# All four engines' step lists rewritten in a one-core transformer layer with attention, state-space mixing and experts

## The diff under test

The four lists are replaced; the steps themselves, their number and their instructions stay. In the first 150 us: VectorE plays `rms.1`, `tokens.0`, `oT.1`, `parts.1` and `copies.1` ahead of `evacuate.0`, `angles.2`, `turns.2`, `products.1` and all that follows of the convolution kernel; TensorE plays `pack` and `PV.0` elsewhere among the score fills, `taps.0` behind `PV.1`, and `qT.1.*` and `PV.3` elsewhere; ScalarE plays `exp.0.0` and `exp.0.1` among the scores of pairs 1 and 2, and the later `turns` and `powers` behind more of batch 0; GpSimd plays `rope.1.*` after `mask.0.3` and before `exponents.1`. Later, `rows.q` of TensorE and `x_norm.2`, `tokens.8`, `place.0`, `h_norm.3` of VectorE stand at other places. The expert units keep their order among themselves, with slightly other places of the `blkT`, `weigh`, `pairs` and `out_begin` steps between them. The heads of the lists:

```diff
--- before
+++ after
 PE_ORDER = steps("""
-    xT.0 qkv.0 fold1 fold2 fold3 fold4 vectors qT.0.0 qT.0.1 qT.0.2 qT.0.3 qT.0.4 qT.0.5 s.0.0.0 s.0.0.1 s.0.0.2
-    s.0.0.3 s.0.0.4 s.0.0.5 s.0.1.0 s.0.1.1 s.0.1.2 s.0.1.3 s.0.1.4 s.0.1.5 s.0.2.0 s.0.2.1 s.0.2.2 s.0.2.3 pack
-    s.0.2.4 s.0.2.5 s.0.3.0 PV.0 s.0.3.1 s.0.3.2 xT.1 s.0.3.3 s.0.3.4 s.0.3.5 qkv.1 taps.0 s.0.4.0 PV.1 s.0.4.1
-    s.0.4.2 s.0.4.3 s.0.4.4 s.0.4.5 s.0.5.0 s.0.5.1 s.0.5.2 s.0.5.3 s.0.5.4 s.0.5.5 s.0.6.0 s.0.6.1 s.0.6.2 s.0.6.3
-    s.0.6.4 taps.1 s.0.6.5 PV.2 s.0.7.0 s.0.7.1 s.0.7.2 s.0.7.3 s.0.7.4 s.0.7.5 taps.2 rows.0 rows.1 qT.1.0 qT.1.1
-    qT.1.2 qT.1.3 qT.1.4 qT.1.5 PV.3 s.1.0.0 s.1.0.1 s.1.0.2 s.1.0.3 s.1.0.4 s.1.0.5 s.1.1.0 s.1.1.1 s.1.1.2 s.1.1.3
-    s.1.1.4 rows.2 s.1.1.5 rows.3 s.1.2.0 s.1.2.1 taps.3 yT.0 proj.0 s.1.2.2 s.1.2.3 s.1.2.4 s.1.2.5 PV.4 s.1.3.0
-    s.1.3.1 x1T.0 s.1.3.2 s.1.3.3 s.1.3.4 xT.2 rows.4 s.1.3.5 qkv.2 kernel.0 s.1.4.0 kernel.1 kernel.2 s.1.4.1
-    cross.0 s.1.4.2 s.1.4.3 kernel.3 s.1.4.4 s.1.4.5 PV.5 s.1.5.0 s.1.5.1 kernel.4 s.1.5.2 s.1.5.3 kernel.5 s.1.5.4
-    s.1.5.5 kernel.6 kernel.7 s.1.6.0 rows.5 attnT.0 s.1.6.1 s.1.6.2 PV.6 s.1.6.3 s.1.6.4 film.0.0 s.1.6.5 s.1.7.0
-    film.0.1 s.1.7.1 s.1.7.2 film.0.2 film.0.3 s.1.7.3 s.1.7.4 s.1.7.5 qT.2.0 qT.2.1 dft.0.0 dft.0.1 dft.0.2 qT.2.2
-    dft.0.3 qT.2.3 qT.2.4 dft.0.4 dft.0.5 s.2.0.0 s.2.0.1 dft.0.6 dft.0.7 s.2.0.2 s.2.0.3 PV.7 s.2.0.4 s.2.0.5 rows.6
-    s.2.1.0 s.2.1.1 conv.0.0 rows.7 s.2.1.2 s.2.1.3 conv.0.1 yT.1 conv.0.2 proj.1 s.2.1.4 s.2.1.5 conv.0.3 conv.0.4
-    conv.0.5 conv.0.6 s.2.2.0 s.2.2.1 conv.0.7 s.2.2.2 x1T.1 s.2.2.3 s.2.2.4 cross.1 s.2.2.5 PV.8 s.2.3.0 s.2.3.1
-    s.2.3.2 xT.3 s.2.3.3 s.2.3.4 s.2.3.5 qT.2.5 attnT.1 qkv.3 hT.0 s.2.4.0 rows.8 up.0.0 s.2.4.1 up.0.1 up.0.2 up.0.3
-    PV.9 film.1.0 s.2.4.2 s.2.4.3 film.1.1 film.1.2 s.2.4.4 s.2.4.5 film.1.3 s.2.5.0 down.0.0 s.2.5.1 down.0.1
...
+    xT.0 qkv.0 fold1 fold2 fold3 fold4 vectors qT.0.0 qT.0.1 qT.0.2 qT.0.3 qT.0.4 s.0.0.0 s.0.0.1 s.0.0.2 s.0.0.3
+    s.0.0.4 s.0.0.5 s.0.1.0 pack s.0.1.1 s.0.1.2 s.0.1.3 s.0.1.4 s.0.1.5 s.0.2.0 s.0.2.1 s.0.2.2 s.0.2.3 s.0.2.4
+    s.0.2.5 qT.0.5 PV.0 s.0.3.0 s.0.3.1 s.0.3.2 xT.1 s.0.3.3 s.0.3.4 s.0.3.5 qkv.1 s.0.4.0 s.0.4.1 s.0.4.2 s.0.4.3
+    s.0.4.4 s.0.4.5 s.0.5.0 rows.0 s.0.5.1 PV.1 s.0.5.2 s.0.5.3 taps.0 s.0.5.4 s.0.5.5 s.0.6.0 s.0.6.1 s.0.6.2
+    s.0.6.3 s.0.6.4 s.0.6.5 s.0.7.0 PV.2 s.0.7.1 s.0.7.2 s.0.7.3 s.0.7.4 qT.1.0 qT.1.1 qT.1.2 taps.1 s.0.7.5 qT.1.3
+    qT.1.4 rows.1 s.1.0.0 s.1.0.1 s.1.0.2 s.1.0.3 s.1.0.4 s.1.0.5 s.1.1.0 taps.2 PV.3 rows.2 s.1.1.1 s.1.1.2 s.1.1.3
+    s.1.1.4 s.1.1.5 qT.1.5 rows.3 taps.3 yT.0 proj.0 s.1.2.0 s.1.2.1 s.1.2.2 s.1.2.3 s.1.2.4 PV.4 s.1.2.5 s.1.3.0
+    s.1.3.1 s.1.3.2 s.1.3.3 s.1.3.4 x1T.0 xT.2 cross.0 kernel.0 kernel.1 s.1.3.5 qkv.2 kernel.2 s.1.4.0 kernel.3
+    kernel.4 attnT.0 s.1.4.1 s.1.4.2 s.1.4.3 s.1.4.4 rows.4 s.1.4.5 kernel.5 kernel.6 kernel.7 PV.5 s.1.5.0 s.1.5.1
+    film.0.0 s.1.5.2 s.1.5.3 film.0.1 s.1.5.4 s.1.5.5 s.1.6.0 s.1.6.1 film.0.2 rows.5 film.0.3 s.1.6.2 s.1.6.3
+    s.1.6.4 PV.6 s.1.6.5 s.1.7.0 s.1.7.1 s.1.7.2 s.1.7.3 dft.0.0 rows.6 dft.0.1 dft.0.2 s.1.7.4 s.1.7.5 dft.0.3
+    dft.0.4 dft.0.5 qT.2.0 qT.2.1 dft.0.6 dft.0.7 qT.2.2 qT.2.3 qT.2.4 PV.7 conv.0.0 rows.7 qT.2.5 yT.1 s.2.0.0
+    s.2.0.1 s.2.0.2 proj.1 s.2.0.3 s.2.0.4 conv.0.1 s.2.0.5 s.2.1.0 s.2.1.1 s.2.1.2 s.2.1.3 s.2.1.4 s.2.1.5 s.2.2.0
+    conv.0.2 conv.0.3 conv.0.4 conv.0.5 s.2.2.1 conv.0.6 conv.0.7 s.2.2.2 x1T.1 cross.1 s.2.2.3 s.2.2.4 s.2.2.5
+    s.2.3.0 s.2.3.1 PV.8 s.2.3.2 xT.3 s.2.3.3 s.2.3.4 attnT.1 s.2.3.5 qkv.3 s.2.4.0 s.2.4.1 s.2.4.2 hT.0 up.0.0
+    up.0.1 s.2.4.3 s.2.4.4 up.0.2 s.2.4.5 s.2.5.0 up.0.3 PV.9 s.2.5.1 down.0.0 down.0.1 down.0.2 down.0.3 s.2.5.2
...
 ACT_ORDER = steps("""
-    s.0.1.0 s.0.1.1 s.0.1.2 s.0.1.3 s.0.1.4 s.0.1.5 s.0.2.0 s.0.2.1 s.0.2.2 s.0.2.3 s.0.2.4 s.0.2.5 exp.0.0 exp.0.1
-    exp.0.2 turns.0 powers.0 s.0.3.0 s.0.3.1 s.0.3.2 xT.1 s.0.3.3 s.0.3.4 s.0.3.5 exp.0.3 qkv.1 turns.1 powers.1
-    s.0.4.0 s.0.4.1 s.0.4.2 s.0.4.3 s.0.4.4 s.0.4.5 s.0.5.0 s.0.5.1 s.0.5.2 s.0.5.3 s.0.5.4 exp.0.4 s.0.5.5 s.0.6.0
-    s.0.6.1 s.0.6.2 exp.0.5 s.0.6.3 s.0.6.4 turns.2 s.0.6.5 s.0.7.0 s.0.7.1 s.0.7.2 powers.2 s.0.7.3 s.0.7.4 exp.0.6
-    s.0.7.5 exp.0.7 turns.3 qT.1.0 qT.1.2 qT.1.4 powers.3 s.1.0.0 s.1.0.1 s.1.0.2 s.1.0.3 s.1.0.4 s.1.0.5 s.1.1.0
-    s.1.1.1 s.1.1.2 s.1.1.3 s.1.1.4 s.1.1.5 exp.1.0 s.1.2.0 exp.1.1 s.1.2.1 s.1.2.2 s.1.2.3 s.1.2.4 s.1.2.5 exp.1.2
-    s.1.3.0 s.1.3.1 s.1.3.2 s.1.3.3 s.1.3.4 xT.2 s.1.3.5 qkv.2 exp.1.3 x1T.0 s.1.4.0 s.1.4.1 s.1.4.2 s.1.4.3 s.1.4.4
-    s.1.4.5 exp.1.4 s.1.5.0 s.1.5.1 cross_exp.0 s.1.5.2 s.1.5.3 s.1.5.4 s.1.5.5 exp.1.5 s.1.6.0 s.1.6.1 s.1.6.2
-    attnT.0 s.1.6.3 s.1.6.4 s.1.6.5 s.1.7.0 exp.1.6 s.1.7.1 s.1.7.2 s.1.7.3 s.1.7.4 s.1.7.5 exp.1.7 qT.2.0 qT.2.2
...
+    s.0.1.0 exp.0.0 s.0.1.1 s.0.1.2 s.0.1.3 s.0.1.4 s.0.1.5 exp.0.1 s.0.2.0 s.0.2.1 s.0.2.2 s.0.2.3 s.0.2.4 turns.0
+    s.0.2.5 powers.0 s.0.3.0 s.0.3.1 s.0.3.2 xT.1 s.0.3.3 s.0.3.4 s.0.3.5 qkv.1 s.0.4.0 s.0.4.1 s.0.4.2 exp.0.2
+    s.0.4.3 s.0.4.4 exp.0.3 s.0.4.5 s.0.5.0 s.0.5.1 s.0.5.2 s.0.5.3 exp.0.4 s.0.5.4 s.0.5.5 s.0.6.0 exp.0.5 s.0.6.1
+    s.0.6.2 s.0.6.3 s.0.6.4 s.0.6.5 turns.1 s.0.7.0 s.0.7.1 s.0.7.2 s.0.7.3 powers.1 qT.1.0 s.0.7.4 exp.0.6 qT.1.2
+    turns.2 powers.2 s.0.7.5 exp.0.7 qT.1.4 s.1.0.0 s.1.0.1 s.1.0.2 s.1.0.3 s.1.0.4 turns.3 powers.3 s.1.0.5 s.1.1.0
+    s.1.1.1 s.1.1.2 s.1.1.3 s.1.1.4 exp.1.0 s.1.1.5 exp.1.1 s.1.2.0 s.1.2.1 s.1.2.2 s.1.2.3 s.1.2.4 s.1.2.5 s.1.3.0
+    s.1.3.1 s.1.3.2 s.1.3.3 s.1.3.4 x1T.0 xT.2 exp.1.2 s.1.3.5 cross_exp.0 qkv.2 exp.1.3 s.1.4.0 s.1.4.1 s.1.4.2
+    s.1.4.3 s.1.4.4 s.1.4.5 exp.1.4 attnT.0 s.1.5.0 s.1.5.1 s.1.5.2 s.1.5.3 s.1.5.4 s.1.5.5 exp.1.5 s.1.6.0 s.1.6.1
+    s.1.6.2 s.1.6.3 s.1.6.4 s.1.6.5 s.1.7.0 s.1.7.1 s.1.7.2 exp.1.6 s.1.7.3 s.1.7.4 s.1.7.5 exp.1.7 qT.2.0 qT.2.2
...
 POOL_ORDER = steps("""
-    mask.0.0 mask.0.1 exponents.0 exponents.1 mask.0.2 mask.0.3 mask.0.4 mask.0.5 exponents.2 rope.1.0 rope.1.1
-    rope.1.2 exponents.3 trash_rows.1 mask.0.6 mask.0.7 mask.1.0 mask.1.1 root root mask.1.2 mask.1.3 xn.0 rope.2.0
-    rope.2.1 rope.2.2 mask.1.4 mask.1.5 mask.1.6 mask.1.7 trash_rows.2 mask.2.0 root mask.2.1 root shape_out.0 root
-    h.0 mask.2.2 mask.2.3 xn.1 rope.3.0 rope.3.1 rope.3.2 mask.2.4 root mask.2.5 ff_norm.0 root mask.2.6 mask.2.7
-    root mask.3.0 mask.3.1 root shape_out.1 root copies.0 h.1 xn.2 mask.3.2 mask.3.3 mask.3.4 mask.3.5 root ff_norm.1
...
+    mask.0.0 mask.0.1 exponents.0 mask.0.2 mask.0.3 rope.1.0 rope.1.1 rope.1.2 mask.0.4 mask.0.5 exponents.1
+    exponents.2 mask.0.6 mask.0.7 exponents.3 mask.1.0 mask.1.1 root root mask.1.2 mask.1.3 trash_rows.1 rope.2.0
+    rope.2.1 xn.0 mask.1.4 mask.1.5 rope.2.2 mask.1.6 mask.1.7 trash_rows.2 root root mask.2.0 mask.2.1 shape_out.0
+    xn.1 root h.0 mask.2.2 mask.2.3 rope.3.0 rope.3.1 rope.3.2 mask.2.4 mask.2.5 root ff_norm.0 mask.2.6 mask.2.7
+    root mask.3.0 mask.3.1 shape_out.1 root root mask.3.2 mask.3.3 h.1 root xn.2 mask.3.4 mask.3.5 copies.0 root
...
 DVE_ORDER = steps("""
-    steps squares.0 rms.0 rope.0 parts.0 copies.0 vf.0 qT.0.1 vf.1 v.0 qT.0.3 qT.0.5 states pack angles.0 turns.0
-    oT.0 products.0 vf.2 vf.3 amounts.0 angles.1 turns.1 angles.2 turns.2 squares.1 evacuate.0 vectors products.1
-    amounts.1 rms.1 oT.1 angles.3 turns.3 evacuate.1 products.2 amounts.2 parts.1 tokens.0 copies.1 qT.1.1 qT.1.3
-    oT.2 tokens.1 qT.1.5 products.3 oT.3 amounts.3 tokens.2 evacuate.2 tokens.3 v.1 evacuate.3 yT.0 proj.0 x1.0
-    x_norm.0 oT.4 xn.0 first_tap squares.2 rms.2 tokens.4 cross.0 soften.0 oT.5 parts.2 spectra copies.2 film.0.0
-    film.0.1 oT.6 film.0.2 film.0.3 modulate.0 tokens.5 qT.2.1 qT.2.3 spectrum.0 oT.7 tokens.6 tokens.7 yT.1 v.2
-    proj.1 x1.1 x_norm.1 shape_out.0 xn.1 cross.1 h_norm.0 soften.1 h.0 oT.8 qT.2.5 hT.0 squares.3 tokens.8 rms.3
-    film.1.0 film.1.1 film.1.2 oT.9 film.1.3 modulate.1 parts.3 ffT.0 copies.3 ff_norm.0 oT.10 x2_norm.0 tokens.9
-    tokens.10 x2.0 qT.3.1 qT.3.3 spectrum.1 oT.11 gates.0 tokens.11 yT.2 route.0 proj.2 weights.0 v.3 place.0 qT.3.5
...
+    steps squares.0 rms.0 rope.0 parts.0 v.0 copies.0 vectors vf.0 qT.0.1 vf.1 qT.0.3 states pack angles.0 turns.0
+    qT.0.5 products.0 oT.0 amounts.0 angles.1 turns.1 squares.1 rms.1 vf.2 tokens.0 vf.3 oT.1 parts.1 copies.1
+    evacuate.0 angles.2 turns.2 products.1 amounts.1 qT.1.1 qT.1.3 angles.3 turns.3 products.2 amounts.2 oT.2
+    evacuate.1 products.3 tokens.1 v.1 amounts.3 oT.3 tokens.2 tokens.3 evacuate.2 evacuate.3 yT.0 qT.1.5 proj.0 x1.0
+    x_norm.0 first_tap xn.0 oT.4 cross.0 soften.0 squares.2 rms.2 spectra tokens.4 oT.5 film.0.0 film.0.1 tokens.5
+    film.0.2 film.0.3 modulate.0 oT.6 parts.2 copies.2 tokens.6 qT.2.1 spectrum.0 qT.2.3 oT.7 tokens.7 qT.2.5 yT.1
+    proj.1 x1.1 v.2 x_norm.1 xn.1 shape_out.0 cross.1 h_norm.0 soften.1 h.0 hT.0 oT.8 squares.3 rms.3 film.1.0
```

(50 more changed lines are left out.)

74 lines of the change are left out of this document (34 added, 40 removed).

## The computation

```python
# attention: 16 heads of 8, 4 key/value heads, RMS norm and rope on q and k, causal, capped scores
scores = jnp.tanh(jnp.einsum('bqhd,bkhd->bhqk', q, k) / np.sqrt(8) / 50) * 50
y = softmax(where(causal, scores, -inf)) @ v @ w_o
# text/vision mixing: cross attention gives c_t; FiLM, S4D (long convolution by FFT), FiLM, MLP
x = layernorm(x_text) * (1 + mod_gate * scale_in) + mod_gate * shift_in     # scale, shift from c_t
K = 2 * einsum('dn,dnl->dl', dC, exp(dtA[:, :, None] * arange(L))).real     # the convolution kernel
y = irfft(rfft(x) * rfft(K)) + x * D_skip
y = y * (1 + mod_gate * scale_out) + mod_gate * shift_out
xt = x_text + y;  xt = layernorm(xt + gelu(layernorm(xt) @ W1 + b1) @ W2 + b2)
# experts: 2 shared, 8 routed, the top 2 of each token
moe = shared.mean(0) + einsum('te,etd->td', w, y_experts)
```

## Where the time went without the edit

| | before |
|---|---|
| median of 3 launches | 583.14 us (579.77 to 583.29) |
| the profiled execution | 577.98 us, span 576.1 us |
| TensorE busy | 446.4 us, 77% |
| VectorE busy | 353.4 us, 61% |
| ScalarE busy | 328.7 us, 57% |
| GpSimd busy | 256.1 us, 44% |
| mean granted TensorE clock | 0.896 |
| chain that ended last | VectorE 30%, TensorE 27%, GpSimd 16%, issue 13%, ScalarE 9%, DMA 4% |

### Profiler output for the unedited kernel

One profiled execution on the slowest core, in us unless ns is written; L12 is line 12 of the kernel. 1 busy time (PEld: TensorE's weight loads), 2 busy tenths in 40 slices (PEclk: granted clock), 3 DMA queues, 4 the chain that ended last, 5 costly groups with the idle time before them and its releaser, 6 DMA issues.

```text
span 576.1 us, 9657 instructions
## 1 busy us (share of the span) xinstructions
PE 446.4 (77%) x3361; PEld 316.5 (55%) x3361; DVE 353.4 (61%) x983; ACT 328.7 (57%) x567; POOL 256.1 (44%) x306
## 2 busy tenths in 40 slices
...
GB/s 93 264 180 154 8 76 3 0 1 116 16 2 74 20 0 2 1 2 1 1 1 1 74 2 0 51 180 172 82 234 229 172 56 168 266 199 240 292 107 36
DMA packets 39919, 51.53 MB, mean 89 GB/s; under 512 B 8768, under 2 KB 29024, under 8 KB 39872
## 3 DMA queue, kind: packets, MB, share of 16 engines
...
## 4 chain that ended last, share of the span: by engine, by line
DVE 30%; PE 27%; POOL 16%; issue 13%; ACT 9%; DMA 4%; POOLq 0%; SPq 0%; DVEq 0%; ACTq 0%
POOL expert_rows L1302 5%; PE ring_s L957 3%; PE bank_d L865 3%; DMA token_pairs<-y_blk,x_blk 3%; ACT probs L1082 3%; POOL token_pairs L1311 3%; PE ring_s L760 2%; POOL rstd L1188 2%; DVE stats L1502 2%; PE bank_o L775 2%; PE ring_s L747 2%; PE bank_o L987 2%; DVE fa L1514 2%; PE bank_m L641 2%; PE ring_u L852 1%
## 5 line engine op out<-in xcount | busy, mean ns | idle before, releaser
L1082 ACT ACTIVATE probs<-ring_s 128x512 f32<-128x512 f32 (+1 forms) x192 | 92.1, 523 | 32.6 <-PE ring_s L760 30.8
L1254 POOL TENSOR_SCALAR_AFFINE_SELECT probs<-probs 128x256 f32<-128x256 f32 (+1 forms) x96 | 53.0, 584 | 105.7 <-ACT probs L1088 105.7
L760 PE MATMUL ring_s<-qT,kT 128*128 128x512 bf16 (+3 forms) x256 | 66.2, 332 | 26.7 <-ACT probs L1082 21.9
L1135 ACT ACTIVATE g_ring<-ring_s,w_blk 128x128 f32<-128x128 f32 x184 | 52.4, 368 | 55.7 <-PE ring_s L957 55.7
L1088 ACT ACTIVATE probs<-probs 128x2560 f32<-128x2560 f32 x32 | 74.4, 2336 | 1.4
L1188 POOL TENSOR_TENSOR rstd<-var_eps,neg_half 128x4 f32<-128x4 f32 x24 | 25.1, 1045 | 102.8 <-DVE var_eps L1507 102.8
L1311 POOL DMA_INDIRECT token_pairs<-y_blk,x_blk x46 | 44.9, 975 | 39.1 <-DVE y_blk L1838 31.0
L775 PE MATMUL bank_o<-probs,vv 128*32 128x128 f32 (+3 forms) x512 | 44.2, 493 | 21.0 <-POOL probs L1254 21.0
L957 PE MATMUL ring_s<-xT_blk,w_blk 128*128 128x128 f32 x368 | 51.0, 283 | 7.8 <-DVE xT_blk L1831 4.5
L760 PEld LDWEIGHTS ring_s<-qT,kT 128*128 128x128 bf16 x256 | 21.6, 101 | 63.0 <-ACT probs L1082 49.8
L957 PEld LDWEIGHTS ring_s<-xT_blk,w_blk 128*128 128x128 f32 x368 | 46.4, 197 | 10.1 <-issue 7.0
...
## 6 DMA issues: line engine op xcount, KB each, us to landing
...
```

The source lines that it names most:

```text
L760: last = mm(bank[:, c:c + w], kT[:, r, p // 2, P * j:P * (j + 1)], qT[:, p, P * j:SEQ], start=True, stop=True)
L1082: f(probs[:, pair % PAIRS_HELD, BASE[n]:BASE[n] + WIDTH[n]], ring_s[k % 2][:, 0:WIDTH[n]], ACT.Tanh, scale=1.0 / (CAP * float(np.sqrt(np.f ...
L1135: last = f(g_ring[:, s % RING, P * n:P * (n + 1)], ring_s[s % 2][:, P * n:P * (n + 1)], ACT.Gelu, bias=w_blk[:, k % SLOTS, HID + n:HID + n ...
L1254: last = g.affine_select(out=v, in_=v, compare_op=ALU.is_ge, fill=0.0, base=0, pattern=[[0, v.shape[1]], [1, P]], channel_multiplier=-1)
```

## Timing with the edit

Change in run time: -3.8%.

| | before | after |
|---|---|---|
| median of 10 launches | 583.22 us | 562.59 us |
| ratio, after to before | | 0.9619, 95% interval 0.9576 to 0.9661 |
| the profiled execution's span | 576.1 us | 563.3 us |
| TensorE busy | 446.4 us | 451.4 us |
| VectorE busy, 983 instructions in both | 353.4 us | 330.3 us |

The kernel is faster by 20.6 us between the medians, 3.5%, and by 3.8%, some 22 us, by the ratio. The profiled executions lie 12.8 us apart, since the one of before is among its quicker launches (577.98 us against a median of 583.22) and the one of after (565.09 us) is slower than all ten that the median of 562.59 is taken from. So the size of the gain is taken from the launches, and the traces are read for where and how.

What follows compares the result with a forecast made beforehand. It held that time moves only where an engine waits behind work that something else needs sooner, before 150 us on VectorE's chain. 583 - 11 (front) + 3 (later waits) - 1 (clock) = 574 us, range 564 to 584.

Steps and rivals of the forecast that it cites:

- the front gain: Before 150 us: batch 1's preparation no longer waits on VectorE behind the convolution kernel's pieces; cap about 14 us, 11 taken.
- 23 us of VectorE's work that leaves the way: Before 150 us: about 23 us of VectorE's convolution kernel work no longer delays batch 1; not all of it gained.
- The front term: Before 150 us: 11 us taken off for batch 1's earlier preparation, under a cap of about 14 us.
- The later term: Behind the front: TensorE's later work gives some gain back, 3 us deducted for new waits as x_norm.2 and tokens.8 come later.
- The strongest way to the other side: Convolution kernel's quarters delay film.0 and VectorE blocks batch 2's preparation: some 15 us cost, 587 us or more; no separate chance.
- TensorE's clock: TensorE's sparse stretch at a granted clock of 0.75 becomes denser, which gains 1 us.

Runs made afterwards that it cites:

- two mirror kernels: Old and new lists joined at one cut: new order up to it and old behind, 576.2 us; old up to it and new behind, 573.8 us.

## Afterwards

### Why the prediction was wrong

**The main cause.** The new lists are faster mostly because fewer of the VectorE instructions that GpSimd slows stand beside GpSimd's wide tensor operations (160 columns or more). VectorE's same 983 instructions take 330.3 us instead of 353.4. Of those that stand beside a wide operation, 27 are stretched by over 0.3 us in the kernel before and 6 in the kernel after, though the two engines overlap in about as many instructions (88 and 82). With GpSimd's wide tensor operations replaced by narrow ones of about the same duration, the old lists took 557.4 us and the new ones 558.3: the whole gain of 20.6 us goes away with these operations, 26.5 us won by the old order and 4.3 by the new.

**The direction and the place of the front gain: right.** The forecast said that the convolution kernel's quarters stood ahead of batch 1's preparation in VectorE's list. They did: batch 1's heads start at 94.24 us instead of 116.09. With four of these steps put back ahead of the preparation (angles.2, turns.2, products.1, amounts.1) they start at 103.52 and the kernel takes 567.7 us, 5.1 more than the new lists. The forecast's count of 23 us of VectorE's work that leaves the way was short: products.1 and amounts.1 leave it too, 3.9 us (79.68 to 83.62 in the kernel before). The new lists bring the preparation 29 us forward on VectorE (its cast begins at 76.92 instead of 106.23) and the heads 22: ScalarE is busy with batch 0 and the convolution kernel up to 94.24.

**The front term, 11 us: too large by itself, about right beside the new rest.** The new order of the first 130 us alone, before the old order of all the rest, gave 6.8 us (ratio 0.9883); added to the new rest it gave 11.2 us by the medians (573.8 to 562.6) and 13 by the ratios. With the new front alone the film step of batch 0 comes only at 169.13 us (154.12 with all lists new). That this is why the 22 us won at batch 1's heads shrink is not shown: with the wide operations replaced, the old order's film step is 11 us late as well, and it costs nothing at the end.

**The later term, 3 us of loss: the step that failed, with the wrong sign.** The forecast held that the time can move only where an engine waits behind work needed later. So it took VectorE's durations from the rows as fixed, had no term for shorter ones, and deducted 3 us for new waits behind the front. The new order of everything behind 130 us gave 9.2 us by itself (ratio 0.9842) and 13.6 on top of the new front (576.2 to 562.6). Behind 130 us VectorE's excess over its usual durations falls from 27 us to 13, and ahead of 130 us from 15 to 6 (estimates from the two traces, by the median of each line and form). The two mirror kernels say the same: VectorE's busy time falls by 9.3 us with the new front alone and by 14.7 with the new rest alone.

**How the rows should have been read.** The chain of before gave 16.8 us for angles.3 to amounts.2, with an evacuation and a cast in it; without those two it was 16.3. The same steps took 10.7 us where GpSimd's wide operations were not beside them. One form of one line (L1455, a tensor_scalar of 128x512) took 2.02, 0.49 and 2.02 us at its three turns from 57 to 113 us of the trace of before, a mean of 1507 ns, which says that the time hangs on what runs beside it and not on the operation alone. A sum of durations taken from a disturbed stretch prices the move, but not the stretch that vanishes with it.

The Trainium skill has the rule that was missed, on its page "SBUF — State Buffer", section "Who interferes with whom": a VectorE instruction in a two-port mode, or with two SBUF inputs while the GpSimd operation reads SBUF, can't run beside it; whichever came first holds the shared pair. The trace agrees in kind: the tensor_scalar with one SBUF input that began at 90.13 ended at 92.15, 0.3 us behind the end of the GpSimd operation that began at 89.49, and the cast of 106.23 ended at 108.17, 0.1 us behind the one that began at 106.12. Whether they ran in a two-port mode, no trace says.

**The strongest way to the other side**, that the displaced kernel quarters make the first film step late: it did not come, the film step comes 19.4 us sooner. Its price of 15 us was not tested. Another bad place in VectorE's list costs about as much: with batch 2's parts put ahead of the spectra, VectorE stood 8.98 us before GpSimd's rope and the kernel took 577.5 us, 14.9 more than the new lists. That figure belongs to other steps and doesn't confirm the forecast's.

**TensorE's clock, 1 us:** the mean granted clock is 0.896 before and 0.900 after. From 100 to 150 us it rises from 0.75 to 0.83, but the traces give it no price.

Left open: how the 20.6 us divide between VectorE's stretch, GpSimd's own and the order. The two kernels without the wide operations end alike, at 557.4 and 558.3 us, and a limit that is common to both could hide a price of the old order there; no run tests that. Open too is why the new front and the new rest together give 5 to 6 us more than the sum of the two, hardly more than the intervals allow.
